# A two-layer image kernel: another order of the steps on each engine in the scan layer

**Trace summary.** One profiled execution on the slowest core, in us unless ns is written; L12 is line 12 of the kernel. 1 busy time (PEld: TensorE's weight loads), 2 busy tenths in 40 slices (PEclk: granted clock), 3 DMA queues, 4 the chain that ended last, 5 costly groups with the idle time before them and its releaser, 6 DMA issues. The chain is left out here.

```text
span 19481.5 us, 265854 instructions
## 1 busy us (share of the span) xinstructions
PE 16213.7 (83%) x71884; PEld 6078.0 (31%) x71884; DVE 17515.2 (90%) x12669; ACT 12420.1 (64%) x13763; POOL 14115.8 (72%) x6340
## 2 busy tenths in 40 slices
PE   8999998888888888888888888888888888888887
PEld 5665555222222222222222222222222222222222
DVE  5565665999999999999999999999999999999999
ACT  5556665666666666666666666666666666666666
POOL 0000000888888888888888888888888888888888
PEclk9888888999999999999999999999999999999998
DMA  3322231666666666666666666666666666666665
GB/s 90 72 59 59 70 89 51 204 209 210 208 210 208 211 208 210 209 210 207 210 209 210 208 209 209 210 210 209 210 208 210 209 211 208 210 210 210 208 211 194
DMA packets 1146992, 3592.65 MB, mean 184 GB/s; under 512 B 152160, under 2 KB 252624, under 8 KB 1137488
## 3 DMA queue, kind: packets, MB, share of 16 engines
q1 hardware_dynamic: 1146704, 3589.23, 57.4%
HBM read 3399.90 MB, written 188.74 MB: 184 GB/s over the span
## 5 line engine op out<-in xcount | busy, mean ns | idle before, releaser
L1346 POOL TENSOR_TENSOR m_hc<-m_h,m_hc 128x1024 f32<-128x1024 f32 x4608 | 10787.1, 2360 | 1939.6 <-DVE m_h L1315 1938.7
L1315 DVE TENSOR_TENSOR_SCAN m_h<-m_decay,m_h,m_slots 128x1024 f32<-128x1024 f32 x3456 | 8069.9, 2342 | 442.4 <-DVE m_slots L1299 401.7
L1355 POOL TENSOR_TENSOR m_bsb<-m_du,m_bsb 128x1024 f32<-128x1024 f32 x1152 | 2711.8, 2354 | 3409.1 <-DVE m_du L1337 3409.1
L1076 PE MATMUL m_y_ps<-m_hc,m_ident 64*64 64x512 f32 x36864 | 4740.6, 613 | 0.3 <-POOL m_hc L1346 0.3
L1068 PE MATMUL m_slots<-m_parts,m_sel 96*128 96x512 bf16 x6912 | 2258.9, 411 | 2504.8 <-DVE m_h L1315 2504.8
L1299 DVE TENSOR_TENSOR m_slots<-m_du,m_slots 128x1024 f32<-128x1024 f32 x3456 | 4155.9, 1210 | 137.0 <-PE m_slots L1068 125.5
L1257 ACT ACTIVATE m_decay<-m_delta,m_a_neg 128x1024 f32<-128x1024 f32 x3456 | 3760.7, 1139 | 129.1 <-DVE m_h L1315 122.1
L1252 ACT ACTIVATE m_slots<-m_delta,m_a_neg 128x1024 f32<-128x1024 f32 x1152 | 1282.3, 1113 | 3095.3 <-DVE m_h L1315 3095.3
L1315 DVE TENSOR_TENSOR_SCAN m_h<-m_slots,m_h,m_bsb 128x1024 f32<-128x1024 f32 x1152 | 2678.1, 2325 | 0.9 <-ACT m_slots L1252 0.9
L1068 PEld LDWEIGHTS m_slots<-m_parts,m_sel 96*128 96x128 bf16 x6912 | 423.0, 99 | 5251.1 <-DVE m_h L1315 4639.4
L1076 PEld LDWEIGHTS m_y_ps<-m_hc,m_ident 64*64 64x64 f32 x36864 | 1164.2, 136 | 2775.9 <-issue 2775.9
(11 more groups left out here) (223 smaller groups left out, 18232.7 us busy)
## 6 DMA issues: line engine op xcount, KB each, us to landing
m_hc<-c_scratch SPq DMA_DIRECT2D x4608, 512.0 KB, 4.9
m_bsb<-b_scratch SPq DMA_DIRECT2D x1152, 512.0 KB, 4.2
m_u<-u_scratch SPq DMA_DIRECT2D x288, 256.8 KB, 5.1
m_u<-u_scratch SPq DMA_DIRECT2D x288, 256.5 KB, 4.7
f_big<-in_x_dram SPq DMA_DIRECT2D x144, 512.0 KB, 6.8
u_scratch<-f_acc SPq DMA_DIRECT2D x288, 256.0 KB, 3.2
m_ures<-u_scratch SPq DMA_DIRECT2D x576, 128.0 KB, 4.1
out_dram<-m_ost SPq DMA_DIRECT2D x576, 128.0 KB, 2.3
```

The costliest lines, as they stand in the source:

```text
L1076: mm = pe.matmul(y_ps[j * C:(j + 1) * C, r, :], ident[r * C:(r + 1) * C, r * C:(r + 1) * C], hc[r * C:(r + 1) * C, n % RING, j * TOK:(j + ...
L1315: dve.tensor_tensor_scan(h[:, n, :], a, b, h[:, n, MAC - 1:MAC], ALU.mult, ALU.add).then_inc(scan_done, 1)
L1346: pool.tensor_tensor(hc[:, n % RING, :], h[:, n, :], hc[:, n % RING, :], ALU.mult).then_inc(hc_done, 1)
L1355: pool.tensor_tensor(b, du[q][:, :, :].rearrange("p j t -> p (j t)"), b, ALU.mult).then_inc(dbuy_done, 1)
```

**Timings so far.**

| | us |
|---|---|
| time, median of 3 runs | 19448.49 (19441.54 to 19451.96) |
| time of the profiled execution | 19484.77 |
| its span | 19481.5 |
| VectorE busy, whole span | 17515.2 (90%) |
| TensorE busy | 16213.7 (83%) |
| GpSimd busy | 14115.8 (72%) |
| ScalarE busy | 12420.1 (64%) |
| VectorE busy, 3700 to 19480 us | 15188.44 of 15780.00 |
| GpSimd busy, the same stretch | 13862.73 |
| TensorE busy, the same stretch | 12849.51 |
| granted TensorE clock, the same stretch | 0.92 |

**Task.**

```
xz = u @ in_proj_w.T;  xh, z = xz[:, :128], xz[:, 128:]
xc = silu(conv_b + sum_k xh_padded[k:k+L] * conv_w[:, k])
dt, Bm, Cm = split(xc @ x_proj_w.T)
delta = softplus(dt @ dt_proj_w.T + dt_proj_b);  A = -exp(A_log)
h = h * exp(delta[:, None] * A) + (delta * xc)[:, None] * Bm[None, :]     # for each token
y = (h @ Cm + xc * D) * silu(z)
p = y @ out_proj_w.T @ proj_w.T + proj_b
out = silu(layernorm(p) * ln_g + ln_b) + x
```

**Modification.** Only the five order lists are changed; the steps, their code and the waits written in them are the same, apart from those waits on the PSUM banks of the projections that are worked out from TensorE's list. On VectorE, `input0 scan0 input1 scan1`, `input8 scan8 lo input9 scan9` and `input12 scan12 input13 scan13` become pairs of products followed by pairs of scans, and `input5` moves ahead of `scan4`. TensorE, ScalarE, GpSimd and the DMA queue get lists of their own to go with it.

```diff
 PE_ORDER = order("""
-    sum11- sum12- b1 sum13- sum14- conv0+ conv1+ sum15- b3 b4 z+ skip sum0 sum1 b5 sum2 bc+ b7 pout- sum3
-    b8 var- sum4 sum5 b9 dt0+ dt1+ sum6 sum7 b11 sum8 b12 sum9 b13 soft0+ soft1+ b15 sum10 b0+
+    sum1 var- b7 b8 b9 sum2 dt0+ dt1+ sum3 sum4 sum5 b11 sum6 sum7 sum8 sum9 b12 b13 soft0+ soft1+ b15 sum10
+    sum11 sum12 b0+ b1+ sum13 conv0++ conv1++ b3+ sum14 sum15 b4+ z++ skip+ sum0+ b5+ pout bc++
 """)
 ACT_ORDER = order("""
-    exp14- delta exp15- exp0 exp1 exp2 siluout-- silux+ exp3 exp4 siluz+ exp5 exp7 exp8 exp9 exp6 rows+ hi+
-    square- center- mid+ exp11 exp12 varln- exp10 abs+ sexp+ varexp- plus+ relu+ exp13 sln+ lost+
+    exp2 silux+ siluz+ exp5 exp7 exp8 square- exp6 center- hi+ rows+ varln- exp9 exp11 exp12 mid+ abs+ exp10
+    relu+ sexp+ plus+ exp13 exp15 lost+ varexp- sln+ exp14 delta+ exp0+ exp1+ exp3+ siluout- exp4+
 """)
 DVE_ORDER = order("""
-    scan13-- scan14-- input15-- du- scan15-- input0- scan0- input1- scan1- scan2- gate-- input3- input4-
-    scan3- scan4- input5- scan5- scan6- input7- rest scan7- input8- scan8- lo input9- scan9- scan10- input11-
-    scan11- input12- scan12- input13-
+    scan10- input11- scan11- input12- input13- scan12- scan13- scan14- input15- du scan15- input0 input1 scan0
+    scan1 scan2 input3 gate- scan3 input4 input5 scan4 scan5 scan6 input7 rest+ scan7 input8 input9 lo+ scan8
+    scan9
 """)
 POOL_ORDER = order("""
-    hc11- hc12- hc13- hc14- hc15- input2 hc0 hc1 hc2 input6 hc3 hc4 hc5 hc6 hc7 input10 hc8 hc9 hc10 norm-
-    input14 residual--
+    hc10- hc11- hc12- hc13- hc14- residual- input2 hc15- hc0 input6 input10 hc1 hc2 hc3 hc4 hc5 hc6 hc7 hc8
+    hc9 input14 norm-
 """)
 SP_ORDER = order("""
-    load++ bload6 cload2 cload3 cload4 cload5 cload6 cload7 bload10 cload8 cload9 cload10 cstore+ bload14
-    cload11 res-- cload12 cload13 cload14 cload15 cload0+ bload2+ store-- cload1+
+    cload1 cload2 cload3 bload6 cload4 cload5 bload10 res- cload6 load++ cload7 cload8 cload9 store-- bload14
+    cstore+ cload10 cload11 cload12 cload13 cload14 cload15 cload0+ bload2+
 """)
```

More of the change, by code:

```diff
@@ L41 @@
 PE_ORDER = order("""
-    sum11- sum12- b1 sum13- sum14- conv0+ conv1+ sum15- b3 b4 z+ skip sum0 sum1 b5 sum2 bc+ b7 pout- sum3
-    b8 var- sum4 sum5 b9 dt0+ dt1+ sum6 sum7 b11 sum8 b12 sum9 b13 soft0+ soft1+ b15 sum10 b0+
+    sum1 var- b7 b8 b9 sum2 dt0+ dt1+ sum3 sum4 sum5 b11 sum6 sum7 sum8 sum9 b12 b13 soft0+ soft1+ b15 sum10
+    sum11 sum12 b0+ b1+ sum13 conv0++ conv1++ b3+ sum14 sum15 b4+ z++ skip+ sum0+ b5+ pout bc++
 """)
 ACT_ORDER = order("""
-    exp14- delta exp15- exp0 exp1 exp2 siluout-- silux+ exp3 exp4 siluz+ exp5 exp7 exp8 exp9 exp6 rows+ hi+
-    square- center- mid+ exp11 exp12 varln- exp10 abs+ sexp+ varexp- plus+ relu+ exp13 sln+ lost+
+    exp2 silux+ siluz+ exp5 exp7 exp8 square- exp6 center- hi+ rows+ varln- exp9 exp11 exp12 mid+ abs+ exp10
+    relu+ sexp+ plus+ exp13 exp15 lost+ varexp- sln+ exp14 delta+ exp0+ exp1+ exp3+ siluout- exp4+
 """)
 DVE_ORDER = order("""
-    scan13-- scan14-- input15-- du- scan15-- input0- scan0- input1- scan1- scan2- gate-- input3- input4-
-    scan3- scan4- input5- scan5- scan6- input7- rest scan7- input8- scan8- lo input9- scan9- scan10- input11-
-    scan11- input12- scan12- input13-
+    scan10- input11- scan11- input12- input13- scan12- scan13- scan14- input15- du scan15- input0 input1 scan0
+    scan1 scan2 input3 gate- scan3 input4 input5 scan4 scan5 scan6 input7 rest+ scan7 input8 input9 lo+ scan8
+    scan9
 """)
 POOL_ORDER = order("""
-    hc11- hc12- hc13- hc14- hc15- input2 hc0 hc1 hc2 input6 hc3 hc4 hc5 hc6 hc7 input10 hc8 hc9 hc10 norm-
-    input14 residual--
+    hc10- hc11- hc12- hc13- hc14- residual-- input2 hc15- hc0 input6 input10 hc1 hc2 hc3 hc4 hc5 hc6 hc7 hc8
+    hc9 input14 norm-
 """)
 SP_ORDER = order("""
-    load++ bload6 cload2 cload3 cload4 cload5 cload6 cload7 bload10 cload8 cload9 cload10 cstore+ bload14
-    cload11 res-- cload12 cload13 cload14 cload15 cload0+ bload2+ store-- cload1+
+    cload1 cload2 cload3 bload6 cload4 cload5 bload10 res- cload6 load++ cload7 cload8 cload9 store-- bload14
+    cstore+ cload10 cload11 cload12 cload13 cload14 cload15 cload0+ bload2+
 """)
```

**Effect.** The edit saved 1.6% of the run time.

| | before | after |
|---|---|---|
| time, median of 4 runs (us) | 19448.83 (19441.54 to 19451.96) | 19123.44 (19117.2 to 19146.26) |
| ratio of the times | | 0.9835, 95% interval 0.9818 to 0.9852 |
| span of the profiled execution (us) | 19481.5 | 19125.7 |
| VectorE busy, 10000 to 14380 us | 4220.64 | 4262.71 |
| GpSimd busy, the same | 3849.83 | 3918.56 |

The kernel became 325 us faster, 325.4 / 288 = 1.13 us a tile. From one `du` to the next VectorE needs 54.60 us (10040.39 to 10094.99 us); before, the steps were 55.23, 56.62 and 55.42 us for three tiles in a row, 55.8 us on average, so the 55.4 us of the prediction was a little short.

What follows compares the result with a forecast made beforehand. VectorE, busy 96% of the time from 3700 us on, was taken to set layer 1's end. Saving 1.9 us a tile less waits of 0.7 and 0.3 was netted at 1.0, 290 us over 288 tiles: 19160 us, range 18930 to 19490.

Steps and rivals of the forecast that it cites:

- the 55.4 us of the prediction: Layer 1, VectorE before the change: each of the 288 tiles was taken to cost it about 55.4 us.
- its first term: VectorE: seven of eight scans right behind their own product go, 7 x 0.27 = 1.9 us a tile, 540 us in all.
- A wait of 0.7 us for b15: VectorE at product 15: it needs only 9.0 us for that stretch, so waits about 0.7 us for TensorE's b15.
- A wait of 0.3 us at product 5: VectorE at product 5: b5, behind z, skip and sum0, is wanted a product earlier; a likely wait, perhaps 0.3 us.
- The prediction's way to a slower kernel: GpSimd idles some 4 us before product 10; hc9 comes late, sum9 holds b12, VectorE waits 2.5 us more: 19880 us.

**Why the prediction came out right, and which of its terms did not.**

**The main cause.** On VectorE a scan that stands right behind the product it reads starts 1.40 us after it, where an instruction that doesn't read it starts after 1.12 us. The new order leaves one of eight such neighbours in a tile; 7 x 0.27 = 1.9 us. With only VectorE's neighbours put back in the changed kernel it took 19433.15 us, 310 us more than 19123.44 and as long as before: 1.9 us a tile came back, and a wait at scan 10 (below) shrank by 0.85 us. The prediction took this as its first term, and it held.

**The other lists are a condition and no gain of their own.** With three of the new VectorE pairs and all other lists old, the kernel took 19454.65 us, as before: six of the eight neighbours in a tile were gone, worth 1.6 us, and 1.5 us a tile of waits for TensorE and ScalarE took their place. Neither the pairs alone nor the other lists alone moved the time; both together save 1.7%.

**A wait of 0.7 us for b15: this term was wrong.** b15 is TensorE's broadcast for product 15, and it stands behind b13 and the softplus sum. The prediction had VectorE need 9.0 us from product 12 to product 15, which it does (8.98 us), and carried over the 9.0 us between the starts of b13 and b15 from the kernel before. In the changed kernel they are 7.31 us apart, and product 15 doesn't wait. The 9.0 us were no property of the softplus matmuls: in the kernel before TensorE had idled 2.04 us ahead of b13 and ran the first 3.3 us of them at a granted clock of 0.50 (1.2 GHz), in every third tile 5.9 us. In the changed kernel it came from 3.66 us of sums, with 0.97 us of idle time, and stayed at 1.00 (2.4 GHz). The Trainium skill, "TensorE: Matmul & The Clock Gate", Part 1, has the same two rates and says that the array falls to the lower one when it is idle. By that the matmuls behind a wait may cost double, and the trace agrees that they may: four `pout` matmuls took 3.17 us behind a wait of 2.16 us, and 1.88 us behind one of 2.31 us two tiles on.

**A wait of 0.3 us at product 5: wrong too.** The prediction had b5, the broadcast for product 5, come late behind z, skip and `sum0`. These ran at the full clock (1.00 from 10000.00 to 10002.70 us) and were over before scan 3 was; b5 waited 0.22 us for that scan, and product 5 for nothing.

**What was missed on the other side: 1.27 us at scan 10.** In the changed kernel scan 10 waits in every tile for its decay, `exp10` on ScalarE: 80 waits in 4380 us, 101.6 us. In TensorE's new list b9 stands right behind b8, so TensorE idles 3.36 us until scan 7 is over, then runs `sum2` and `dt` (1.99 and 3.47 us) at a clock of 0.50 to 0.56, and `abs` and `exp10` come behind them. With `exp10` moved ahead of `abs` the time stayed, at 19127.25 us, as products 11 and 12 and the gate then waited 0.26, 0.36 and 0.34 us for TensorE, whose chain of work from b9 on was as late as before. With `sum2` and `sum3` moved ahead of b9, into the idle time, the waits were gone and the kernel took 18742.55 us. That is shown. `abs` came 2.43 us sooner after b9, 1.92 us of it `sum2`'s and 0.52 us from b9 at the full clock. How the time saved divides between the sums moved off the way and the clock is not shown. An estimate: eight sum matmuls at the full clock take 1.02 us (10044.45 to 10045.47 us in the changed kernel), 0.9 us less than `sum2` took. With the 0.52 us of b9, the full clock alone might have brought the start of `dt` 1.4 us sooner.

**And a small gain that was missed.** The kernel before lost 34.3 us in 4380 us, 0.43 us a tile, to product 15 in every third tile; that went too. The sum by the measured terms is 1.9 + 0.43 - 1.27 = 1.06 us a tile, against 1.13 measured; the prediction had 1.9 - 0.7 - 0.3, rounded up to 1.0. The first term was right, but that the total came out is luck: what was wrongly counted (1.0 us of waits) and what was missed (1.27 - 0.43 = 0.84 us) were of nearly one size.

**GpSimd.** The prediction's way to a slower kernel (19880 us) had GpSimd idle 4 us for the B row of state 10, and thereby hold back b12, the broadcast for product 12. It did wait for that row, 162.0 us in 81 times, 2.0 us a tile. But it was busy for only 3918.56 of the 4380 us, and product 12 of VectorE did not wait.

**What to carry to other kernels.**

When one engine is nearly full, look at its instructions that read what the one before wrote: put an independent one between, and then give every engine that feeds it the order in which the pair is wanted, since the reordering alone may bring nothing, as here. A duration of TensorE may be carried into a new order only with its granted clock: look at what it does ahead of it, before and after. If an engine idles for a wait in its list and has ready work right behind that wait, move the work ahead of it; here, removing a single wait further down that chain only moved the loss to the next ones.

**What the runs showed of the hardware.**

- A VectorE product of 128 x 1024 f32 and the scan that reads it: 1.40 us from start to start; from a product to an instruction that does not read it, 1.12 us. In the profile this shows as 0.19 us of idle time, 0.08 us less than it costs, since independent neighbours overlap. The Trainium skill, "VectorE: DVE Perf Modes", section "The DRAIN you can't avoid", says that eight copies with a semaphore after each take as long as eight with one only after the last. If that held for a scan that waits for its product, the pairs would bring nothing. Here the measurement decides: 0.27 us for each such neighbour, seven in each of 288 tiles.
- TensorE's `dt` matmuls took 3.47 us for four at a granted clock near 0.5 and 1.02 us for two at 1.00; the softplus sum took 9.0 to 10.2 us or 7.3 us from b13 to b15, with a granted clock of 0.50 for the first 3.3 to 5.9 us or 1.00 throughout. Behind waits of nearly one length (2.16 and 2.31 us) the clock was once at the lower level and once at the full one.
- The mean granted clock went along only loosely with the time: 0.92 over 10000 to 14380 us before, 0.90 in the faster changed kernel, 0.84 with `exp10` moved (same time), 0.96 with the two sums moved (1.32 us a tile less). The mean clock alone does not tell the time.
